# A vision tower layer with routed experts: rows emptied at counted places, GpSimd's subtractions moved, and the last three slot tiles' answers placed by products

**Profile.** The page is one execution under the profiler, slowest core; times in us unless marked ns, Lnnn a source line. Parts: engine busy times, 40 slices in busy tenths (PEclk is TensorE's granted clock), DMA queues, the critical chain, the costliest instruction groups (busy, mean ns, idle before and its releaser), DMA issues.

```text
span 322.1 us, 9390 instructions
## 1 busy us (share of the span) xinstructions
PE 243.7 (76%) x3764; PEld 224.4 (70%) x3764; DVE 218.2 (68%) x493; ACT 127.6 (40%) x295; POOL 132.1 (41%) x214
## 2 busy tenths in 40 slices
PE   2959783794689948986866702799999999999640
PEld 2958573583667947865765701799999999999640
DVE  0175663177984878689687897389987666776445
ACT  1221511253262512346001406497566666665310
POOL 2090300008000090063075372066888788785510
PEclk9997995599585975999575555999999999999985
DMA  7999998000004400310044173512112111210037
GB/s 254 411 386 349 323 296 344 6 2 2 4 2 173 176 2 2 135 43 4 2 133 161 38 258 108 201 31 60 48 55 65 48 60 61 61 44 22 28 85 222
DMA packets 20154, 37.89 MB, mean 118 GB/s; under 512 B 1960, under 2 KB 16928, under 8 KB 19088
## 3 DMA queue, kind: packets, MB, share of 16 engines
q1 hardware_dynamic: 17808, 31.83, 29.7%
q0 software_dynamic: 1872, 4.49, 3.9%
q10 hardware_dynamic: 432, 0.97, 0.9%
HBM read 22.95 MB, written 14.33 MB: 116 GB/s over the span
## 4 chain that ended last, share of the span: by engine, by line
PE 33%; DVE 7%; DMA 6%; POOL 3%; issue 3%; SPq 1%; ACT 0%; POOLq 0%; DVEq 0%
PE psum L1160 12%; PE psum L1189 8%; PE psum L1173 4%; PE psum L1191 4%; POOL xs L509 3%; DMA xg<-xs 2%; PE psum L984 2%; DMA ys<-y_out,slot_row 2%; PE psum L1135 1%; DMA final<-ys 1%; SPq L386 1%; PE psum L1092 1%; DVE xt L740 1%; DMA xs<-X,slots 1%; DVE xt_lo L749 1%
## 5 line engine op out<-in xcount | busy, mean ns | idle before, releaser
L423 POOL TENSOR_TENSOR rstd<-var_eps,minus_half 128x4 f32<-128x4 f32 (+2 forms) x7 | 7.8, 1121 | 101.2 <-DVE var_eps L680 69.7
L1189 PE MATMUL psum<-wr,h_hi 128*128 (+1 forms) x138 | 42.7, 371 | 2.6 <-DVE h_lo L930 2.6
L1160 PE MATMUL psum<-wr,xg_hi 128*128 (+1 forms) x138 | 40.4, 347 | 0.0
L1191 PE MATMUL psum<-wr,h_lo 128*128 (+1 forms) x138 | 34.6, 251 | 0.0
L472 POOL DMA_INDIRECT ys<-y_out,slot_row x23 | 26.2, 1137 | 16.1 <-DVE y_out L920 14.2
L1160 PE MATMUL psum<-wr,xg_lo 128*128 (+1 forms) x92 | 31.4, 342 | 0.0
L1092 PE MATMUL psum<-V,St 32*32 32x17 f32 x1536 | 19.9, 197 | 13.2 <-issue 12.3
L1092 PEld LDWEIGHTS psum<-V,St 32*32 32x32 f32 x1536 | 18.6, 129 | 16.1 <-issue 13.9
L509 POOL DMA_INDIRECT xs<-X,slots x16 | 18.9, 1179 | 23.1 <-DVE X L856 19.0
L1189 PEld LDWEIGHTS psum<-wr,h_hi 128*128 128x128 f32 x138 | 26.0, 188 | 3.1 <-issue 3.0
L614 ACT ACTIVATE qkT<-psum,qkb 128x512 f32<-128x512 f32 x20 | 13.7, 687 | 35.2 <-PE psum L1029 35.1
(11 more groups left out here) (169 smaller groups left out, 644.2 us busy)
## 6 DMA issues: line engine op xcount, KB each, us to landing
raw_e<-in_w_exp SPq DMA_DIRECT2D x8, 1344.0 KB, 6.3
xs<-blank SPq DMA_DIRECT2D x1, 8840.0 KB, 35.5
xg<-xs SPq DMA_DIRECT2D x23, 136.0 KB, 2.1
patches<-in_xT SPq DMA_DIRECT2D x3, 768.0 KB, 10.8
raw_small<-in_wqkv SPq DMA_DIRECT2D x2, 896.0 KB, 8.7
final<-ys SPq DMA_DIRECT2D x8, 192.0 KB, 3.8
patches<-in_xT SPq DMA_DIRECT2D x2, 384.0 KB, 6.1
raw_out<-in_wout SPq DMA_DIRECT2D x1, 768.0 KB, 13.5
```

What stands on the lines that cost most here:

```text
L1160: ins = nc.tensor.matmul(o, x[:, b, s], w_cols(e, part * HID + half * HALFH, HALFH), start=(j == 0), stop=(j == 4))
L1189: nc.tensor.matmul(acc[:, 0:2 * D], h_hi[:, b, s], w_cols(e, at, 2 * D), start=(c == 0), stop=False, skip_group_check=True)
L1191: ins = nc.tensor.matmul(acc[:, 0:D], h_lo[:, b, s], w_cols(e, at, D), start=False, stop=(c == HC - 1), skip_group_check=True)
```

**Old kernel.**

- median of 3 runs (lowest to highest): 324.47 us (323.53 to 328.47)
- profiled execution, own time: 323.88 us
- its span: 322.1 us
- busy: PE, DVE, ACT, POOL: 243.7, 218.2, 127.6, 132.1 us
- write that empties xs (8840 KB), issue to landing: 35.5 us, issued at 14.0
- DMA share, 0 to 30 us and 30 to 60 us: 0.98, 0.88
- PE busy, 90 to 126 us, at granted clock 0.78: 28.64 of 36 us
- DVE busy, 140 to 200 us: 49.82 of 60 us
- PE busy, 200 to 260 us and 260 to 290 us: 58.32 of 60, 30.00 of 30 us

**Computes.**

```python
h = _L0_tok_ref(x, ...)                      # patches @ W + b + pos_emb
h = h + _L0_attn_ref(_layernorm(h), ...)     # 12 heads, 16 tokens an image
h = h + _L0_ffn_ref(_layernorm(h), ...)
# inside _L0_ffn_ref
x = x + (o @ proj_w.T + proj_b)
xn2 = _layernorm(x, norm2_w, norm2_b).reshape(-1, C)
top_vals, top_idx = jax.lax.top_k(xn2 @ w_gate, 2)
gates = jax.nn.softmax(top_vals, axis=-1)
gates_full = jnp.zeros((T, E), xn2.dtype).at[jnp.arange(T)[:, None], top_idx].add(gates)
h = jax.nn.gelu(xn2 @ w1 + bb1, approximate=False)     # for each expert
acc = acc + g[:, None] * (h @ w2 + bb2)
```

**Change tried.** Four things are done. The slots' memory is no longer emptied as a whole: once the experts' counts are known, 128 blank rows are written behind the last row of each expert (and one block for slot tiles without rows). GpSimd's low-part subtractions go to VectorE, its row biases become products with a matrix of ones (project), its scaling for Y goes to ScalarE, and V's evictions go from VectorE to ScalarE. The last expert's load is issued by ScalarE. Of the 23 slot tiles only the first 20 send their answers through memory; the last three are split into a high and a low part and multiplied by a 0/1 matrix (meets) into the banks that already hold the experts' bias, while the sent answers are added to R.

```diff
-ROOM = T // P
+ROOM = T // P + 1
+DIRECT = 3
+SENT = SLOT_TILES - DIRECT
+SUM_BANKS = (6, 7, 4, 5)
...
-            sp.dma_start(xs.rearrange("(t p) c -> p t c", p=P),
-                         blank[:, :].unsqueeze(1).to_broadcast([P, EMPTY + 1, ROW])).then_inc(preset, 16)
+            sp.dma_start(xs[EMPTY * P:(EMPTY + 1) * P, :], blank[:, :]).then_inc(preset, 16)
+
+            sp.dma_start(ys[0:JUNK, :].rearrange("(t p) d -> p t d", p=P),
+                         blank[:, 0:D].unsqueeze(1).to_broadcast([P, JUNK // P, D])).then_inc(zeroed, 16)
...
+            sp.wait_ge(ends_ready, 1)
+            for e in range(EXPERTS):
+                end = sp.value_load(ends[0:1, e:e + 1], min_val=0, max_val=EMPTY * P)
+                sp.dma_start(xs[bass.ds(end, P), :], blank[:, :]).then_inc(preset, 16)
+            sp.wait_ge(preset, 16 * (EXPERTS + 1))
             sp.wait_ge(scattered, 16 * 2 * TILES)
             load_slots(0)
             load_slots(1)
-            sp.wait_ge(exp_lo, LOW_PARTS * 6)
-            load_expert(7)
...
-            sp.wait_ge(y_sent, 16 * SLOT_TILES)
+            sp.wait_ge(y_sent, 16 * SENT)
...
-            def split_small(n):
-                pool.wait_ge(small_hi, (1, 3)[n])
-                nc.gpsimd.tensor_tensor(qkv_lo[n][:, :, :], raw_small[n][:, :, :], qkv_hi[n][:, :, :].bitcast(F32),
-                                        ALU.subtract).then_inc(small_lo, 1)
...
-                elif stage[0] == "post":
...
-                if k >= 2:
+                if 2 <= k < SENT + 2:
                     send_answers(k - 2)
...
+                elif kind == "v":
...
+                    nc.scalar.activation(V[:, t:t + 2, :, 0:HD], src, ACT.Copy).then_inc(ring_free[RING[stage] % 2], 1)
...
+            act.wait_ge(exp_lo, LOW_PARTS * (EXPERTS - 2))
+            act.dma_start(raw_e[:, (EXPERTS - 1) % 2, :], w_exp[EXPERTS - 1]).then_inc(ld_e[(EXPERTS - 1) % 2], 16)
             lift_slots(1)
...
+            def split_small(stage):
+
+                n = stage[1]
+                dve.wait_ge(small_hi, (1, 3, 2)[n])
...
+            def split_rows():
...
-            def project(key, g, p, w_hi, w_lo):
-
+            def project(key, g, p, w_hi, w_lo, bias=None):
                 bank = take_ring(key)
+                if bias is not None:
+                    nc.tensor.matmul(bank, ones[:, :], bias.unsqueeze(1).to_broadcast([P, 2, PADN]),
+                                     start=True, stop=False, skip_group_check=True)
...
+            def split_answer(t):
...
+                link(nc.vector.tensor_copy(xg_hi[:, b, 0:D], y_out[t % 2][:, :]))
+                nc.vector.tensor_tensor(xg_lo[:, b, 0:D], y_out[t % 2][:, :], xg_hi[:, b, 0:D].bitcast(F32), ALU.subtract) \
+                    .then_inc(halves_ready, 1)
...
+            def place_answer(t):
...
+                nc.vector.tensor_tensor(meets[:, i % 2, :, :], column[:, :].unsqueeze(1).to_broadcast(shape),
+                                        goal_col[:, i, :].unsqueeze(2).to_broadcast(shape), ALU.is_equal) \
+                    .then_inc(here_ready, 1)
...
+            def give_answers(t):
...
+                for p in range(TILES // PAIR):
+                    for tile in (2 * p, 2 * p + 1):
+                        o = psum[:, SUM_BANKS[p], tile % 2 * PADN:tile % 2 * PADN + D]
+                        for half in (xg_hi, xg_lo):
+                            ins = nc.tensor.matmul(o, meets[:, i % 2, tile, :], half[:, b, 0:D], start=False,
+                                                   stop=(i == DIRECT - 1 and half is xg_lo), skip_group_check=True)
...
+                if k >= SENT + 3:
+                    give_answers(k - 3)
...
+            give_answers(SLOT_TILES - 1)
```

More of the change, by code:

```diff
@@ L64 @@
[L64 to L73, removed]
+    tok.0.0 add.0.0 tok.0.1 add.0.1 ln.0.0 low.0 tok.1.0 turn.0.0 lift.0.0 add.1.0 tok.1.1 qk.0.0.0 qk.0.0.1
@@ new lines @@
+    add.1.1 ln.0.1 qk.0.0.2 qk.0.0.3 qk.0.0.4 turn.0.1 lift.0.1 score.0.0 rows.0 v.0.0.0 low.2 soft.0.0 qk.0.1.0
+    soft.0.1 v.0.0.1 score.0.1 flip.0.0 soft.0.2 mix.0.0 soft.0.3 mix.0.1 qk.0.1.1 flip.0.1 qk.0.1.2 norm.0.0
+    qk.0.1.3 mix.0.2 mix.0.3 qk.0.1.4 norm.0.1 turn.1.0 lift.1.0 score.0.2 soft.0.4 soft.0.5 proj.0.0.0
+    proj.0.0.1 score.0.3 ln.2.0 v.0.1.0 high.1 flip.0.2 v.0.1.1 turn.2.0 low.1 high.2 lift.2.0 mix.0.4 soft.0.6
+    mix.0.5 soft.0.7 v.1.0.0 lowd.2.0 qk.1.0.0 norm.0.2 qk.1.0.1 flip.0.3 high.3 lowd.2.1 qk.1.0.2 mix.0.6
@@ L193, in vit_moe_kernel @@
         final = sb("final", [P, 2, TILES, D], at=AT_RAW)
+        meets = sb("meets", [P, 2, TILES, P], F32R)
+        column = sb("column", [P, P])
+        tile_first = sb("tile_first", [P, TILES])
+        goal_of = sb("goal_of", [P, DIRECT])
+        goal_wrap = sb("goal_wrap", [P, DIRECT])
+        goal_col = sb("goal_col", [P, DIRECT, TILES])
+        assert place[0] <= AT_MID
         Y = sb("Y", [P, TILES, D], at=AT_MID)
@@ L266, in vit_moe_kernel @@
         b1_all = sb("b1_all", [P, MORE, HC, EXPERTS])
+        rows_hilo = sb("rows_hilo", [P, 4, PADN], F32R)
+        shift = sb("shift", [P, GROUPS, GT])
+        blank = sb("blank", [P, ROW])
+        ends = sb("ends", [P, EXPERTS], I32)
         assert place[0] <= AT_EXP + EXPERTS * W_EXP
@@ L449, in note_slots @@
                     pool.wait_ge(meta_chain, done + 3)
-                    for m, note in enumerate((slot_row, slot_gate)):
-                        nc.gpsimd.tensor_scalar(note[:, t:t + 1], meta[:, m, 0:1], meta[:, m, 1:2], None, ALU.add) \
+                    i = t - SENT
+                    if i == 0:
+                        pool.wait_ge(exp_lo, LOW_PARTS * EXPERTS)
+                        for dst, pattern in ((column[:, :], [[1, P]]), (tile_first[:, :], [[-P, TILES]])):
+                            nc.gpsimd.iota(dst, pattern, base=0, channel_multiplier=0,
+                                           allow_small_or_imprecise_dtypes=True).then_inc(column_made, 1)
+                        pool.wait_ge(column_made, 2)
+                    for m, note in enumerate((slot_row[:, t:t + 1] if i < 0 else goal_of[:, i:i + 1], slot_gate[:, t:t + 1])):
+                        nc.gpsimd.tensor_scalar(note, meta[:, m, 0:1], meta[:, m, 1:2], None, ALU.add) \
                             .then_inc(xg_noted, 1)
                     pool.wait_ge(xg_noted, 2 * t + 2)
+                    if i >= 0:
+                        nc.gpsimd.tensor_scalar(goal_wrap[:, i:i + 1], goal_of[:, i:i + 1], float(T), -float(T),
+                                                ALU.is_ge, ALU.mult).then_inc(goal_chain, 1)
+                        pool.wait_ge(goal_chain, 2 * i + 1)
+                        nc.gpsimd.tensor_tensor(goal_of[:, i:i + 1], goal_of[:, i:i + 1], goal_wrap[:, i:i + 1], ALU.add) \
+                            .then_inc(goal_chain, 1)
+                        pool.wait_ge(goal_chain, 2 * i + 2)
+                        nc.gpsimd.tensor_scalar(goal_col[:, i, :], tile_first[:, :], goal_of[:, i:i + 1], None, ALU.add) \
+                            .then_inc(goal_ready, 1)
                     return
@@ L621, in _ @@
                     nc.scalar.activation(probs, probs, ACT.Exp, scale=SCALES[n]).then_inc(exped, 1)
+                elif kind == "post":
+                    _, _, g = stage
+                    act.wait_ge(shift_ready, g + 1)
+                    for i in range(GT):
+                        t = g * GT + i
+                        ins = nc.scalar.activation(Y[:, t, :], H[:, t, :], ACT.Identity, scale=rstd[:, g, 0, i:i + 1],
+                                                   bias=shift[:, g, i:i + 1])
+                    ins.then_inc(post_done[g], 1)
                 elif stage == ("high", 1):
@@ L632, in _, with copy_gates @@
                     nc.scalar.activation(Lx[:, s, :], Lx[:, s, :], ACT.Exp).then_inc(logit_exped, 1)
+            def copy_gates(g):
+                act.wait_ge(gates_turned, g + 1)
+                if g:
+                    act.wait_ge(bias_made, 2)
+                else:
+                    act.wait_ge(xg_noted, 2 * SLOT_TILES)
+                nc.scalar.activation(gatesT[:, :], psum[0:EXPERTS, XT_BANK, :], ACT.Copy).then_inc(gates_copied, 1)
             act.wait_ge(ld_bias, 32)
-            act.wait_ge(setup, 12)
+            act.wait_ge(setup, 13)
             nc.scalar.activation(warm[:, 0:1], ones[:, 0:1].bitcast(F32), ACT.Gelu)
@@ L646, in _ @@
                     gelu(k - 1)
+                if k >= SLOT_TILES - 2 and k < SLOT_TILES:
+                    copy_gates(k - SLOT_TILES + 2)
                 if k in LOOP_HIGH:
                     split_expert_hi(act, EXPERTS - 1, LOOP_HIGH.index(k))
-            for g in range(GROUPS):
-                act.wait_ge(gates_turned, g + 1)
-                nc.scalar.activation(gatesT[:, g, :], psum[0:EXPERTS, UP_BANKS[1][g], :], ACT.Copy).then_inc(gates_copied, 1)
         @block.vector
@@ L691, in normalise @@
```

(114 more changed lines are left out.)

105 lines of the change are left out of this document (45 added, 60 removed).

**Estimate beforehand.** It took the front as bound by waits mostly over VectorE, the slot loop by TensorE, the end by chained transfers. 324.5 less 4.5 (front) and 4.5 (end) gave 315.5, less 1 (emptying write) 314.5 us; range 307 to 320.

**After the run.** The edit saved 3.4% of the run time.

| | before | after |
|---|---|---|
| median, lowest to highest | 325.08 us (323.53 to 328.47) | 313.24 us (312.08 to 315.75) |
| ratio, 95% interval | | 0.9661 (0.9574 to 0.9749) |
| profiled execution, its span | 323.88, 322.1 us | 312.48, 310.3 us |
| busy PE, DVE, ACT, POOL | 243.7, 218.2, 127.6, 132.1 us | 246.6, 216.2, 134.3, 104.5 us |

What follows compares the result with a forecast made beforehand.

Steps and rivals of the forecast that it cites:

- VectorE stalls beside GpSimd's subtractions, and about 10 us of that come back: Front: normalising steps run long beside GpSimd's subtractions; moving these away returns nearly all 10 us of VectorE time.
- The front gains 4.5 us: Front: net 6.4 us of VectorE time freed, about 2 given back by 16 more wide products on TensorE.
- that sum: Front, VectorE time: 10.0 and 4.9 us freed, against 6.0 for three splits and about 2.5 for row splits.
- 4.5 for the row biases alone: Front: row splits about 2.5 us on VectorE, and 16 more wide products on TensorE giving back about 2.
- The emptying write is worth 1 us: Loads freed from the 35.5 us emptying write may give 1 us more.
- Handing rows to slots costs nothing: Hand-over: the eight emptying writes go out while GpSimd still scatters rows, so nothing was counted.
- the way to a kernel no faster than before: Late emptying writes hold slot loads 5 us and VectorE's splits delay the chain: 325 us; chances 0.19 within 2%, 0.03 slower.
- The end gains 4.5 us: End: only earlier answers travel, added during the last tiles; last add near 315, end at 317.5, 4.5 us gained.

**Why the total was near and its terms were not.**

The time came from the front. Up to the last row scatter the changed kernel is 13.8 us ahead (193.5 to 179.7 us), more than the whole span's 11.8. Three of its edits make that, each shown by undoing it alone: the low-part subtractions leaving GpSimd (last scatter 9.0 us later when they go back, 321.62 us in all against 313.24), the 8840 KB emptying write leaving the start (6.7 us later, 320.28 us), V's evictions leaving VectorE (6.5 us later, 317.93 us). Undone together they cost 17.5 us of front and took the kernel to 328.67 us, above the 325.08 of before.

- **VectorE stalls beside GpSimd's subtractions, and about 10 us of that come back.** The stall and its size held. The normalising step (X from H, sixteen times) averaged 999 ns and reached 4029; afterwards it averages 375 and reaches 381, 16 x 0.624 = 10.0 us. But not all of it lay beside subtractions, as I had read. These are the three long pairs of steps in the kernel before, each followed by what GpSimd ran beside it:

```profile
20.59 3.82 DVE L688 TENSOR_SCALAR X<-H,mv,rstd 128x192 f32<-128x192 f32 x2 [1.16 <-POOL rstd L423]
20.88 3.42 POOL L499 TENSOR_TENSOR out_lo<-raw_out,out_hi 128x1536 fp32r<-128x1536 f32 x1 [0.32 <-ACT out_hi L559]
...
34.56 2.16 DVE L688 TENSOR_SCALAR X<-H,mv,rstd 128x192 f32<-128x192 f32 x2 [1.13 <-POOL rstd L423]
34.49 1.83 POOL L495 TENSOR_TENSOR H<-H,rowsb 128x768 f32<-128x768 f32 x1
...
75.20 5.80 DVE L688 TENSOR_SCALAR X<-H,mv,rstd 128x192 f32<-128x192 f32 x2 [1.76 <-POOL rstd L423]
75.13 3.98 POOL L428 TENSOR_TENSOR wide_lo<-raw_small,wide_hi 128x1792 fp32r<-128x1792 f32 x1
79.07 1.81 POOL L495 TENSOR_TENSOR H<-H,rowsb 128x768 f32<-128x768 f32 x1
```

  A pair needs 0.67 us. The second lies beside an addition of row biases, the third beside a subtraction and such an addition behind it. With the subtractions, V's evictions and the emptying write put back, but not the row additions, the step averages 801 ns, 6.8 us lost in all; so about 3 of the 10 us came back because the row biases left GpSimd too. Putting the subtractions alone back made two of the steps take 3.82 us again instead of 0.67, and adding on GpSimd one subtraction whose result nothing reads stretched a VectorE subtraction from 2.02 to 5.37 us. The Trainium skill's page "SBUF — State Buffer", section "Who interferes with whom", says that VectorE and GpSimd share one pair of ports, which is held for a whole instruction while the other blocks; the trace agrees, with 3.35 us lost beside an instruction of 3.61.
- **The front gains 4.5 us.** Mis-sized: it gained 13.8. I netted VectorE's busy time, freed against added, as if each microsecond had the same price on the chain. It has not. The subtractions' edit was worth 10.0 - 6.0 = 4.0 us in that sum and measured 9.0: put back, they held VectorE for 3.15 us near 20 us, TensorE waited 3.93 us for it, its first products for V came 4.7 us later, and the last scatter 9.0. The added split of 1792 elements (2.02 us from 21.84 on) cost about 0.5 of its length, because the VectorE step behind it, which started at 23.89, had to wait for a ScalarE copy until 23.28 anyway. V's evictions were counted at their 4.9 us; put back, they cost 6.5 of front and 4.7 of the median time, so this term was about right. The rest of the front's edits (row biases as products and their split, Y's scaling on ScalarE, a moved order, a new write of 1536 KB to ys) cost 3.7 us, where I had put 4.5 for the row biases alone.
- **The emptying write is worth 1 us.** Mis-sized: 6.7 us of front. I looked for loads that arrive earlier, and those that the front's start waits for hardly did (the output weights land 13.4 us after their issue, 13.7 with the write). The write cost TensorE in another place: two gaps in the mixing products (attention's probabilities times V), in which nothing of the kernel is seen to hold it, are 4.49 and 4.03 us with the write put back and 1.75 and 2.03 us without, 4.7 of the 6.4 us by which the first normalised mix came later. The granted clock from 46 to 56 us is 0.51 with it and 0.66 without. That TensorE's instructions arrive by transfers, which then queue behind the write and behind what it pushed back, fits: the profile lists an instruction queue of 31 packets and 0.51 MB. No run isolated it. The Trainium skill's page "Runtime: NRT & Kernel Launch", section "Instruction fetch mechanics", says that each engine's instructions come in blocks of 16 KiB, 256 instructions, over its own transfer queue, mostly hidden. The packets' size agrees (0.51 MB / 31 = 16.5 KB), and so does the distance of the two gaps: between them TensorE ran 128 products and their 128 weight loads, with the write and without. If the gaps are these transfers, they are not hidden here.
- **Handing rows to slots costs nothing.** It cost 2.4 us: from the last row scatter to the first transposed slot tile it took 7.0 us instead of 4.6. The eight counted writes are issued from 173.81 to 182.97, more than a microsecond apart because the queue reads each count, and the last one lands after the scatters. The chain of waits of the changed kernel:

```profile
182.63 1.95 DMA xs<-blank
184.59 2.03 DMA xg<-xs
```

  The write that lands at 184.58 releases the first slot load. Before, a scatter did (issued at 193.46, load at 195.90, 2.4 us later); that distance from the last scatter at 179.74 would have been 182.2. Late emptying writes were what I had named as the way to a kernel no faster than before, at 5 us and because they stand behind an expert's load in their queue. They cost half of that, and not for that reason: the counts were ready at 172.53, the load was issued by 172.80, and the reading began at 172.86. With the whole emptying put back the hand-over took 4.6 us again, as before the change, instead of 7.0.
- **The end gains 4.5 us.** It gained nothing. From the last answer to the end the time fell from 14.9 to 8.2 us, as meant, but the last answer came 25.8 us after the last transposed slot tile instead of 18.9. Sending all answers through memory again gave 33.0 us for both stretches together, against 34.0. I counted only what stands behind the last answer, and left out that the new work stands in every engine's order ahead of it: VectorE's splits and matrices and the adds of the loaded answers, TensorE's bias products and placing products, and GpSimd's arithmetic on goals. Three engines pay in turn. The first is GpSimd, in its timeline:

```profile
277.08 1.22 POOL L512 DMA_INDIRECT ys<-y_out,slot_row  x1 [0.16 <-issue]
...
280.00 0.23 POOL L484 TENSOR_SCALAR goal_wrap<-goal_of 128x1 f32<-128x1 f32 x1
280.32 0.19 POOL L487 TENSOR_TENSOR goal_of<-goal_of,goal_wrap 128x1 f32<-128x1 f32 x1
280.60 0.34 POOL L490 TENSOR_SCALAR goal_col<-tile_first,goal_of 128x8 f32<-128x8 f32 x1
280.89 0.96 POOL L503 CAST h_hi<-h 128x384 fp32r<-128x384 f32 x2
282.01 1.22 POOL L512 DMA_INDIRECT ys<-y_out,slot_row  x1 [0.16 <-issue]
```

  Before, a tile took 4.34 us at TensorE's pace (busy 22.30 of 22.3 us up to the last transposed tile), and GpSimd waited only 0.4 us of it for the answer; three more operations before each rounding (from 280.00 to 280.89) make GpSimd's tile 4.93 us (277.08 to 282.01), and for these tiles it sets the pace. Its goals end at 280.94, and most of the loss comes after them: the last four answers span 16.7 us, 11.3 with all answers through memory. There TensorE and then VectorE are full:

```profile
287.24 1.56 PE L1314 MATMUL psum<-b2r,gatesT 8*128 8x192 f32 x8
291.85 1.53 PE L1314 MATMUL psum<-b2r,gatesT 8*128 8x192 f32 x8
...
297.74 2.33 DVE L1016 TENSOR_TENSOR R<-R,final 128x384 f32<-128x384 f32 x4
300.10 1.23 DVE L1007 TENSOR_TENSOR meets<-column,goal_col 128x1024 fp32r<-128x1024 f32 x1
301.25 0.41 DVE L984 TENSOR_SCALAR y_out<-psum,slot_gate 128x192 f32<-128x192 f32 x1
```

  TensorE, with the bias products now between the tiles, is busy for 11.18 of the 11.25 us from 284.95 to 296.20. The last answer's products end at 299.67, but VectorE adds loaded answers and builds a matrix until it can scale them at 301.25. From the last transposed tile to the last answer TensorE's busy time rose from 15.93 us (all answers through memory) to 23.58.

That the forecast of 314.5 us came near 313.24 is luck: two terms that were too high (4.5 and 0 for the end and the hand-over, in truth about 0 and -2.4) met one that was far too low (5.5 for the front with the write, in truth 13.8).

**What to carry to other kernels.**

Price work that moves between in-order engines by what waits behind it at its new and its old place, not by its busy time: a split of 2.02 us put where its engine waits anyway cost about 0.5, and an edit that put back a stall of 3.15 us, for which TensorE then waited, cost the front 9.0. When a tail is shortened by work inside the loop, add that work to every engine of the last tiles before counting the gain: here GpSimd had 0.4 us a tile to spare, and TensorE got 7.7 us more to do before the last answer. A large transfer that nothing waits for can still cost the time of engines that no data holds: look at TensorE's gaps without a releaser beside the DMA share.

**What the runs showed of the hardware.**

- VectorE's normalising steps and subtractions beside a GpSimd subtraction are held for nearly the whole of it: 3.15 us lost beside 3.42, and 3.35 beside 3.61.
- Mixing products of 32x32 tiles leave TensorE idle for 1.75 and 2.03 us even with the transfers empty (DMA share 0.02), and for 4.49 and 4.03 us with them full (1.07); between the two gaps it runs 128 products and 128 weight loads in both cases.
- A write whose address the queue reads first takes more than a microsecond to issue: eight of them took from 172.86 us, when the first count was read, to 182.97.
